# Two products of a one-hot similarity mask are done by GpSimd instead of VectorE

## What was changed

Who does the two products, and where they stand.

"Times rank" and "times share" leave VectorE and go to GpSimd, which does them behind its additions of steps n + 2 and n + 3. Three semaphores hand the tile to and fro. VectorE's reciprocal of the share moves up into the place of the first product. In the tail all of it stands in one step. The two helpers for views only change place.

```diff
@@ vector_extras
-            at[TAIL_AT + 1 + 6 * q if kind == "tail" else n + 3] += [("sim", (q, i)) for i in range(3, 6)]
+            at[TAIL_AT + 1 + 6 * q if kind == "tail" else n + 3] += [("sim", (q, i)) for i in range(3, 5)]
@@ pool_extras
             at[(16, 24, 30, 36)[q] if kind == "tail" else n - 1].append(("rn", q))
+            at[TAIL_AT + 1 + 6 * q if kind == "tail" else n + 2].append(("by_rank", q))
+            at[TAIL_AT + 1 + 6 * q if kind == "tail" else n + 3].append(("by_share", q))
@@ conv_kernel
+        best_ready, ranked, one_ready = sem("best_ready"), sem("ranked"), sem("one_ready")
@@ similarity, on VectorE
                     elif i == 1:
                         if q:
                             dve.wait_ge(work_ready, win.ready(win.number(("sT", q - 1))))
-                        link(v.tensor_tensor(hmview(simm), hmview(ch_a), over_centres(least), ALU.is_equal))
+                        v.tensor_tensor(hmview(simm), hmview(ch_a), over_centres(least), ALU.is_equal).then_inc(best_ready, 1)
                     elif i == 2:
-                        link(v.tensor_tensor(hmview(simm), hmview(simm),
-                                             first_w.unsqueeze(1).to_broadcast((P, 2 * HEADS1, CENT)), ALU.mult))
+                        link(v.reciprocal(share, least))
                     elif i == 3:
-                        v.reciprocal(share, least).then_inc(chain, 1)
-                        linked[0] += 1
+                        dve.wait_ge(ranked, win.count1(QUADS, q + 1))
                         link(v.tensor_reduce(mw[:, :], hmview(simm), AX.X, ALU.max))
-                    elif i == 4:
-                        link(v.tensor_tensor(hmview(simm), hmview(simm), over_centres(mw[:, :]), ALU.is_equal))
                     else:
-                        v.tensor_tensor(hmview(simm), hmview(simm), over_centres(share), ALU.mult).then_inc(sim_ready, 1)
+                        v.tensor_tensor(hmview(simm), hmview(simm), over_centres(mw[:, :]), ALU.is_equal).then_inc(one_ready, 1)
@@ extra, on GpSimd
+                    elif kind == "by_rank":
+                        pool.wait_ge(best_ready, win.count1(QUADS, a + 1))
+                        nc.gpsimd.tensor_tensor(hmview(simm), hmview(simm), first_w.unsqueeze(1).to_broadcast((P, 2 * HEADS1, CENT)),
+                                                ALU.mult).then_inc(ranked, 1)
+                    elif kind == "by_share":
+                        pool.wait_ge(one_ready, win.count1(QUADS, a + 1))
+                        nc.gpsimd.tensor_tensor(hmview(simm), hmview(simm), over_centres(share), ALU.mult).then_inc(sim_ready, 1)
```

More of the change, by code:

```diff
@@ L393, in quad_view, with hmview, over_centres @@
             return v[:, 16 * f1:16 * f1 + 16, 16 * f2:16 * f2 + 16]
+        def hmview(ap):
+            return ap.rearrange("p (t m) -> p t m", m=CENT)
+        def over_centres(ap):
+            return ap.unsqueeze(2).to_broadcast((P, 2 * HEADS1, CENT))
         @block.sync
@@ L1035, in _ @@
                     v.tensor_tensor(agg, agg, mask_hm, ALU.mult).then_inc(const_done, 1)
[L1037 to L1041, removed]
             def window(win):
```

## The program it belongs to

```python
sim = jax.nn.sigmoid(sim_beta + sim_alpha * jnp.einsum('bmc,bnc->bmn', cen_n, tok_n))
idx = jnp.argmax(sim, axis=1)
mask = jax.nn.one_hot(idx, sim.shape[1], dtype=sim.dtype).transpose(0, 2, 1)
sim = sim * mask
...
agg = (jnp.einsum('bmn,bnc->bmc', sim, v2) + vc) / (sim.sum(-1, keepdims=True) + 1.0)
out = jnp.einsum('bmn,bmc->bnc', sim, agg)
```

## The kernel as it stood

| what | value |
|---|---|
| time, median of 3 runs | 4704.81 us (4704.39 to 4705.74) |
| the profiled execution's own time | 4699.63 us, span 4697.8 us |
| busy share of the span | PE 97%, PEld 54%, DVE 71%, ACT 51%, POOL 74% |
| mean granted TensorE clock | 0.988 |
| chain of waits, by engine | PE 79%, DVE 15%, issue 3%, ACT 2% |
| chain of waits, lines of the similarity | L1141 2%, L1143 1%, the others below those shown |
| GpSimd's additions (L1282) | 1326 of about 2.39 us |

### One profiled run, no edit

How to read it: one execution, slowest core, us unless ns; L and a number is a source line. 1 busy time by engine, 2 the same in 40 slices (tenths; PEclk the granted TensorE clock), 3 DMA queues, 4 the chain that set the end, 5 groups by cost and what they waited for, 6 DMA issues and landing times.

```text
span 4697.8 us, 67830 instructions
## 1 busy us (share of the span) xinstructions
PE 4554.6 (97%) x23129; PEld 2531.7 (54%) x23129; DVE 3320.6 (71%) x5754; ACT 2397.8 (51%) x4887; POOL 3489.6 (74%) x1554
## 2 busy tenths in 40 slices
PE   7999999999999999999999999999999999999997
PEld 3455555555555555555555555555555555555544
DVE  5877677776777667776777776767777677766773
ACT  2545445455554545545455554544545555454552
POOL 2888777777877777777777777877777787777771
PEclk9999999999999999999999999999999999999998
DMA  4221121212212121122211212112121221212100
GB/s 115 52 68 43 53 64 44 68 37 69 55 48 57 41 76 48 45 55 55 65 48 41 70 42 71 41 53 63 45 67 37 68 56 47 57 41 71 31 25 21
DMA packets 132536, 253.03 MB, mean 54 GB/s; under 512 B 37216, under 2 KB 41824, under 8 KB 132192
## 3 DMA queue, kind: packets, MB, share of 16 engines
q1 hardware_dynamic: 132192, 248.69, 20.0%
HBM read 70.81 MB, written 25.17 MB: 20 GB/s over the span
## 4 chain that ended last, share of the span: by engine, by line
PE 79%; DVE 15%; issue 3%; ACT 2%; SPq 1%; POOL 0%; DMA 0%; ACTq 0%; POOLq 0%; DVEq 0%
PE bank L513 13%; PE bank L733 13%; PE bank L718 12%; PE bank L520 11%; PE bank L526 6%; PE bank L667 6%; DVE mx L974 6%; PE bank L653 5%; PE bank L673 3%; PE bank L685 2%; PE bank L678 2%; DVE simm L1141 2%; PE bank L631 1%; DVE rden L1161 1%; DVE simm L1143 1%
## 5 line engine op out<-in xcount | busy, mean ns | idle before, releaser
L1282 POOL TENSOR_TENSOR psums<-psums,prob 128x1024 f32<-128x1024 f32 x1134 | 2680.7, 2387 | 362.2 <-ACT prob L891 346.8
L974 DVE TENSOR_REDUCE mx<-bank 128x1 f32<-128x512 f32 x3072 | 1983.5, 676 | 569.7 <-PE bank L513 544.6
L891 ACT ACTIVATE prob<-bank 128x512 f32<-128x512 f32 x3072 | 1622.1, 603 | 499.4 <-PE bank L718 492.1
L513 PE MATMUL bank<-ks,qs 96*128 96x512 f32 x3072 | 1372.4, 448 | 34.8 <-DVE mx L974 19.5
L718 PE MATMUL bank<-qs,ks 98*128 98x512 f32 x3072 | 1364.3, 445 | 8.5 <-ACT prob L891 6.8
L1282 POOL TENSOR_TENSOR psums<-prob 128x1024 f32<-128x1024 f32 x192 | 454.3, 2386 | 728.1 <-PE bank L631 638.8
L733 PE MATMUL bank<-prob,vt 128*32 128x512 f32 x6144 | 820.1, 606 | 0.0
L513 PEld LDWEIGHTS bank<-ks,qs 96*128 96x128 f32 x3072 | 586.4, 191 | 401.1 <-DVE mx L974 128.9
L718 PEld LDWEIGHTS bank<-qs,ks 98*128 98x128 f32 x3072 | 585.5, 191 | 279.2 <-issue 91.6
L520 PE MATMUL bank<-xn,wqkv 128*128 128x512 f32 x1152 | 550.7, 615 | 4.8 <-ACT xn L777 3.9
L520 PEld LDWEIGHTS bank<-xn,wqkv 128*128 128x128 f32 x1152 | 213.4, 193 | 284.1 <-issue 250.7
(11 more groups left out here) (114 smaller groups left out, 3469.0 us busy)
## 6 DMA issues: line engine op xcount, KB each, us to landing
ks<-kst SPq DMA_DIRECT2D x576, 128.0 KB, 2.3
qs<-qst SPq DMA_DIRECT2D x1152, 64.0 KB, 2.0
xc<-x SPq DMA_DIRECT2D x75, 512.0 KB, 3.6
xr<-x SPq DMA_DIRECT2D x96, 256.0 KB, 3.2
y<-xr SPq DMA_DIRECT2D x96, 256.0 KB, 2.3
qs<-nmp SPq DMA_DIRECT2D x192, 8.0 KB, 1.9
wqkv<-qkv_t SPq DMA_DIRECT2D x3, 576.0 KB, 8.1
xr<-x SPq DMA_DIRECT2D x3, 512.0 KB, 4.3
```

Source lines behind the costliest of these rows:

```text
L513: return mm(out, qs[0:96, half_buf, h, qt * P:qt * P + P], ks[0:96, buf, h, kh * 512:kh * 512 + 512], start=True, stop=True)
L891: nc.scalar.activation(prob[:, (2 * S + h // 2) % 6, (h % 2) * 512:(h % 2) * 512 + 512], score[(4 * S + h) % 3][:, :], ACT.Exp, scale=SCAL ...
L974: return v.tensor_reduce(mx[:, half, i, m % 2:m % 2 + 1], out[:, :], AX.X, ALU.max)
L1282: nc.gpsimd.tensor_tensor(psums[:, p, :], so_far, prob[:, (2 * S + p) % 6, :], ALU.add).then_inc(sum_done[p], 1)
```

## A guess before measuring

TensorE was taken to set the pace, fed by VectorE through four work banks. Fifteen windows gaining 3.6 - 2 us give 24 us, the tail loses about 2, leaving 22 us of gain: 4683 us, range 4635 to 4745.

## On the chip

The kernel now needs 0.84% more time.

The kernel with the change took 4744.28 us (4741.64 to 4748.17) against 4705.05 us for the kernel before: ratio 1.0084, 95% interval 1.0067 to 1.0101. The profiled execution has a span of 4742.7 us and a mean granted TensorE clock of 0.982 (before: 0.988). No sum rests on that number.

The account below looks back on a forecast made before the run.

Parts of the forecast that it names:

- the price of the first quadrant: First of four quadrants per window: late products on GpSimd were charged a net loss of 2 us.
- a rank product that comes late: First quadrant: rank product behind step 22's additions ends near 2158.2 us, whereas VectorE reached its reduction at 2155.4.
- The late share product: First quadrant: share product behind step 23's additions ends near 2163.9, 1.5 us or more after TensorE's aggregate was already done.
- The gain of the other three quadrants: Second to fourth quadrants: no new wait expected, about 1.2 us gained on the path each, 3.6 us per window.
- The strongest way to be slower: First-quadrant handovers each wait out a GpSimd addition; TensorE stalls about 5 us, others gain 0.8 each: 4744 us; slower: 0.33.

## Looking back

### Why the prediction was wrong

The measured outcome is 0.84% slower, and its main cause is this: in the first of the four quadrants VectorE, which also empties the work banks, now stays away from them for too long. It first waits 3.0 us for GpSimd's product with the rank. Right behind that, its comparison with the greatest, an operation with two inputs in SBUF that the change left on VectorE, starts just after GpSimd has begun a pair of long additions, and is held up until one or both have ended (1.51 or 3.82 us; undisturbed it takes 0.42 us). Before, it took 1.36 us there, held up by GpSimd's scaling of the attention output (128 x 512), but had no wait ahead of it. Wait and comparison together leave one bank taken in 5.6 or 7.9 us, against one in 2.4 us before; TensorE stands for 0.5 and then 1.3 or 3.6 us and goes on at half clock (granted 0.50, that is 1.2 GHz). When only the order on GpSimd was changed in that quadrant, so that the product with the share went ahead of the additions and none ran during the comparison, the comparison took 0.42 us and the kernel 4690.34 us instead of 4744.28. With the product with the rank ahead of its additions too, the wait was gone, the comparison took 1.27 us, and the kernel took 4666.94 us. So the loss goes when the comparison is freed, and without the wait a comparison held up to 1.27 us makes none. What 3.82 us would cost without the wait no run shows.

- **The forecast, 4683 us and faster, failed at the price of the first quadrant.** The prediction charged it a net 2 us per window, for a rank product that comes late and a share product that comes late. Steps 24 and 25, where its delay shows, became 4.3 us longer. The rank product was late as forecast (it ended 3 us after VectorE was ready for it), but this wait alone is the smaller part: with the wait left in place and the comparison freed, steps 24 and 25 were 0.1 us shorter than before; with the wait gone and the comparison at 1.27 us, 1.3 us shorter. So the wait alone is worth about 1.2 us per window, and the comparison held up behind it, with all that follows, 4.4 us more. These two do not simply add up, because a comparison held up to 1.27 us without the wait cost nothing. The prediction priced the operations that moved and put the one that stayed between them at nothing. That one changed its neighbours: before, it came at whatever moment VectorE reached it; after, it comes 1.1 us behind the handover, and GpSimd's long additions start with the handover.
- **The late share product was not waited for.** The prediction had the product with the share end 1.5 us or more after the aggregate that needs it was done before. In the trace after, the aggregate's matmuls never started sooner than 0.6 us after that product's end in the first quadrant of the full windows, and TensorE had no idle time just ahead of them, since it was already later than that. (In four of these windows the aggregate's weight load began 0.07 us behind the product, so it was only just in time.) And with the product with the share back on VectorE the kernel was slower still, 4770.17 us.
- **The gain of the other three quadrants was mis-sized, and this weighs as much.** The prediction took 1.2 us on the path from each, 3.6 us per window. They gave 0.8 us together, 0.1 at step 29 (second quadrant), 0.6 at steps 35 and 36 (third) and nothing in the fourth, though VectorE is relieved of 106 us of busy time in all. That is 2.8 us per window too much, beside 2.3 us too little for the first quadrant; with the first quadrant at the 2 us charged, 0.8 us would still not have paid for it. In most steps TensorE sets the pace: 42 of the 48 change by no more than 0.02 us in the mean, whatever VectorE is spared.
- **The strongest way to be slower was named, with 4744 us, and that is the time measured.** Its number is partly luck: it put 5 us on the first quadrant (4.3 measured) and 2.4 us of gain on the others (0.8 measured), and the two errors lean opposite ways. It blamed the handovers for the whole, not the comparison.
- **The granted clock is part of the loss.** Stretches at half clock that begin in steps 24 and 25 last 24 us before, 89 us after, and 0 us with the comparison freed. In a window with the long stall the weighted values took 1.94 us at 1.2 GHz against 1.06 us at 2.4 GHz in the kernel where TensorE's wait is 0.20 us. What of the loss is the stall and what the slower clock behind it was not separated by a run, because the one brings the other. An estimate: a stretch of 3.4 us at half clock cost 1.7 us where nothing else differed, so the 65 us more of it in the full windows cost about 32 us, 2.3 us per window; TensorE's two idle times there are 2.6 us in the mean. Both are of the same size.

The reading that the comparison is held up by the additions rests on three things: it ends 0.3 us behind the end of an addition, after one or after two of them, in every first quadrant; it takes 0.42 us when none runs; and VectorE's operations of the same size with one of their inputs in PSUM never lengthen. Of these, in the trace after (ns min/median/max):

```profile
L1121 DVE TENSOR_TENSOR ch_a<-bank,rn x64: 423/424/426, 426.0 to 4721.2; 128x256 f32<-128x256 f32 x64
```

The Trainium skill says in "GPSIMD Engine Reference", section "1. Specifications", that GpSimd shares its SBUF interfaces with VectorE and contends with VectorE instructions that have two SBUF inputs; the trace agrees, with 0.42 us alone against 1.51 and 3.82 us beside the additions. What decides whether VectorE gets the gap between two additions is open.

### What to carry to other kernels

When one of several operations on a tile moves to GpSimd, price the ones that stay as well: look at what GpSimd will be doing at the moment they run, since a VectorE operation with two SBUF inputs can lose what is left of a long GpSimd instruction, and all of the next if it follows without a gap (0.42 us became 1.51 and 3.82 us here). Where GpSimd hands a tile to VectorE and will soon get it back, it can pay to let GpSimd wait for it and put its long work behind. With the product with the share ahead of the additions in the first quadrant GpSimd stood idle for 1.59 us there and the kernel took 4690.34 us; with both products ahead it took 4666.94 us, against 4703.64 before. And a wait of an engine ahead of the bottleneck is worth only what the bottleneck then stands: 3 us of VectorE's wait alone cost 1.2 us per window, and a comparison held up to 1.27 us without that wait cost nothing, but one held up to 1.51 or 3.82 us right behind it cost 4.4 us more, the banks being full. So add up the stretches in which the engine that empties the buffers is away, and do not price them one by one.

### What the runs showed of the hardware that was not expected

A VectorE operation of 0.42 us took 3.82 us beside two GpSimd additions of about 2.35 us each that followed one another without a gap, and 1.51 us where it got between them; both began 1.13 to 1.15 us into the first addition. The two products with a broadcast operand took GpSimd 735 and 618 ns for the same 128 x 256 elements, where VectorE takes 0.42 us undisturbed. And the clock fell to 0.50, for 3.4 us or more, behind idle times of TensorE of 0.5 and 1.3 us in all nine full windows that had them. But before, it also fell in step 25 of six of the 14 full windows, where the only idle time of TensorE over 0.08 us in the 10 us ahead was 0.16 us, the same as in the eight windows where it did not fall. What makes the difference is open.
